# A VectorE clamp moved ahead of a key tile's last row maximum

## The diff under test

The loop over the two maxima of a slot is opened, and the clamp of slot 1 is issued between them: the order becomes slot 0 first and second maximum, slot 1 first maximum, clamp, slot 1 second maximum. The instructions, their operands and the semaphores are the same.

```diff
--- before.py
+++ after.py
@@ -708,9 +708,9 @@
             nc.vector.tensor_scalar(dl[:, side, n], dj[:, u, n], const[:, par, side, n:n + 1], EXP_MAX, ALU.add,
                                     ALU.min).then_inc(s["d_ready"], 1)
 
-        def dve_pair(dve, x, n, bank):
-
-            for ab in range(2):
+        def dve_pair(dve, x, n, bank, halves=range(2)):
+
+            for ab in halves:
                 dve.wait_ge(s["mx_ready"], 2 * PAIRN * x + 2 * n + ab + 1)
                 head, part = 2 * (n // MXU) + ab, n % MXU
                 nc.vector.tensor_reduce(mxp[:, head, part:part + 1], mx[:, (bank + ab) % MX_RING, :], AX.X,
@@ -764,16 +764,17 @@
                 for jt in range(NT):
                     for slot in range(2):
                         n = 2 * jt + slot + AHEAD
-                        if n < PAIRN and not last:
-                            dve_pair(dve, c + 1, n, step_bank(jt, slot))
-                        elif n >= PAIRN and more:
-                            dve_pair(dve, c + 2, n - PAIRN, step_bank(jt, slot))
-                        if slot == CLAMP_SLOT:
-                            g, k = R_AHEAD + (jt + D_AHEAD) // 2, (jt + D_AHEAD) % 2
-                            if g < 2 * UNITS:
-                                dve_d(dve, c, par, nth, g, k)
-                            elif not last:
-                                dve_d(dve, c + 1, 1 - par, nth + par, g - 2 * UNITS, k)
+                        for ab in range(2):
+                            if slot == CLAMP_SLOT and ab == 1:
+                                g, k = R_AHEAD + (jt + D_AHEAD) // 2, (jt + D_AHEAD) % 2
+                                if g < 2 * UNITS:
+                                    dve_d(dve, c, par, nth, g, k)
+                                elif not last:
+                                    dve_d(dve, c + 1, 1 - par, nth + par, g - 2 * UNITS, k)
+                            if n < PAIRN and not last:
+                                dve_pair(dve, c + 1, n, step_bank(jt, slot), (ab,))
+                            elif n >= PAIRN and more:
+                                dve_pair(dve, c + 2, n - PAIRN, step_bank(jt, slot), (ab,))
                         if n + 1 == PAIRN and not last:
                             dve_m(dve, c + 1, 1 - par, nth + par)
                         if jt == NT - 1 and slot == ACC_SLOT:
```

## The program it belongs to

```python
x = L0_attn_hidden_states                      # (1, 4096, 256)
# attention, on the layer-normed x
attn_scores = einsum('bihd,bjhd->bhij', q, k) / scale
logits = li[:, :, None, :] + lj[:, None, :, :] + rel_b   # three relations for each (query, key)
relation_probs = softmax(logits, axis=-1)
bias = einsum('bijk,hk->bhij', relation_probs, logical_bias)
attn_scores = attn_scores + gate * bias
attn_weights = softmax(attn_scores, axis=-1)
out = einsum('bhij,bjhd->bihd', attn_weights, v)
x = x + out @ Wo.T + bo
# then x + top-2 mixture of experts of layernorm(x)
```

## The kernel as it stood

| what | value |
|---|---|
| time, median of 3 | 4546.25 us (4544.65 to 4565.15) |
| the profiled execution, its own time and span | 4540.25 us, 4538.5 us |
| VectorE busy, share of the span | 3815.9 us, 84% |
| TensorE (matmul) busy | 3592.7 us, 79% |
| ScalarE busy | 3321.6 us, 73% |
| GpSimd busy | 2042.4 us, 45% |
| attention loop, 500 to 3000 us: VectorE busy | 2389.71 of 2500 us |
| the same stretch: ScalarE busy | 2242.26 of 2500 us |
| the same stretch: TensorE busy (matmul) | 2098.28 of 2500 us |
| the same stretch: GpSimd busy | 1260.45 of 2500 us |

### Its profile

How to read it: one execution, slowest core, us unless ns; L and a number is a source line. 1 busy time by engine, 2 the same in 40 slices (tenths; PEclk the granted TensorE clock), 3 DMA queues, 4 the chain that set the end, 5 groups by cost and what they waited for, 6 DMA issues and landing times. The chain is left out here.

```text
span 4538.5 us, 243862 instructions
## 1 busy us (share of the span) xinstructions
PE 3592.7 (79%) x106896; PEld 2680.9 (59%) x106896; DVE 3815.9 (84%) x6310; ACT 3321.6 (73%) x3946; POOL 2042.4 (45%) x1816
## 2 busy tenths in 40 slices
PE   7548888888888888888888888888888866399991
PEld 4306666666566666656666666666666655277771
DVE  4299999999899999999999999999999814277773
ACT  2008888988898898988898989999999961144440
POOL 0014445554454555544454555555555531533335
PEclk8659999999999999999999999999999996699996
DMA  5312222222222222222222222222222244344433
GB/s 105 73 38 68 67 68 68 71 70 66 65 70 67 67 69 70 66 67 68 66 70 67 71 69 68 68 70 66 75 64 70 67 120 140 121 151 147 154 127 120
DMA packets 368338, 371.66 MB, mean 82 GB/s; under 512 B 108416, under 2 KB 342272, under 8 KB 363296
## 3 DMA queue, kind: packets, MB, share of 16 engines
q1 hardware_dynamic: 358080, 338.08, 27.3%
q0 software_dynamic: 6144, 16.79, 1.2%
q10 hardware_dynamic: 3040, 0.98, 0.1%
HBM read 99.58 MB, written 46.40 MB: 32 GB/s over the span
## 5 line engine op out<-in xcount | busy, mean ns | idle before, releaser
L716 DVE TENSOR_REDUCE b_mxp<-b_mx 128x1 f32<-128x512 f32 x4096 | 2572.8, 679 | 126.5 <-PE b_mx L832 102.2
L690 ACT ACTIVATE b_pr<-b_sc 128x1024 f32<-128x1024 f32 x2048 | 1982.0, 1020 | 418.5 <-PE b_sc L813 399.8
L855 PE MATMUL b_acc<-b_pr,vp 128*32 128x128 f32 x32768 | 1141.4, 276 | 29.5 <-issue 27.1
L832 PE MATMUL b_mx<-kst,b_qt 64*128 64x512 f16 x4096 | 818.9, 393 | 413.1 <-DVE b_mxp L716 397.1
L855 PEld LDWEIGHTS b_acc<-b_pr,vp 128*32 128x32 f32 x32768 | 845.6, 110 | 287.4 <-issue 281.7
L613 POOL TENSOR_TENSOR b_ex<-b_ex 128x512 f32<-128x512 f32 x512 | 679.3, 1327 | 604.8 <-ACT b_ex L668 599.4
L801 PE MATMUL b_sc<-b_cm,b_rst 64*128 64x64 f16 x32768 | 765.8, 191 | 169.4 <-ACT b_pr L690 90.4
L801 PEld LDWEIGHTS b_sc<-b_cm,b_rst 64*128 64x128 f16 x32768 | 657.6, 95 | 338.1 <-ACT b_pr L690 147.0
L708 DVE TENSOR_SCALAR b_dl<-b_dj,b_const 128x512 f32<-128x512 f32 x1024 | 774.1, 758 | 67.9 <-ACT b_ex L668 39.2
L623 POOL CAST b_rhi<-b_ex 128x512 f16<-128x512 f32 x512 | 320.5, 626 | 1064.6 <-ACT b_ex L677 761.0
L813 PE MATMUL b_sc<-b_qt,kst 64*128 64x64 f16 x32768 | 686.4, 191 | 45.7 <-issue 42.0
(11 more groups left out here) (144 smaller groups left out, 1753.0 us busy)
## 6 DMA issues: line engine op xcount, KB each, us to landing
b_rst<-b_rhi SPq DMA_DIRECT2D x1024, 128.0 KB
b_rst<-b_rlo SPq DMA_DIRECT2D x512, 128.0 KB
c_w1r<-in_L_ffn_W_dram SPq DMA_DIRECT2D x23, 1024.0 KB, 4.9
c_w2r<-in_L_ffn_W_dram SPq DMA_DIRECT2D x23, 1024.0 KB, 4.9
expert_tokens<-c_zeros SPq DMA_DIRECT2D x23, 512.0 KB, 6.6
c_xb<-expert_tokens SPq DMA_DIRECT2D x23, 512.0 KB
expert_results<-c_y SPq DMA_DIRECT2D x23, 512.0 KB, 2.8
b_qt<-q_parts SPq DMA_DIRECT2D x64, 128.0 KB
```

Of the source, the lines that this page charges most:

```text
L690: nc.scalar.activation(pr[:, jt % 2, half, :], sc[:, half].rearrange("p a b -> p (a b)"), ACT.Exp).then_inc(s["p_ready"], 1)
L716: nc.vector.tensor_reduce(mxp[:, head, part:part + 1], mx[:, (bank + ab) % MX_RING, :], AX.X, ALU.max).then_inc(s["mx_used"], 1)
L832: pe.matmul(mx[:, (bank + ab) % MX_RING, :], qt[rows, slot4, pair, :], kst[rows, pair, j0:j0 + 512], start=True, stop=True).then_inc(s["mx ...
L855: ins = pe.matmul(acc[32 * (h % 4):32 * (h % 4) + 32, h // 4, :], vp[:, jt, VW * h:VW * h + 32], pr[:, jt % 2, h % 2].rearrange("p (a h i) ...
```

## Expected

The prediction took VectorE to set the pace in the attention loop, busy 2389.71 of 2500 us. Of 275 us of clamp excess it took 45%, 125 us, on the path: 4546 - 125 = 4421 us, range 4330 to 4525 us.

## Timing with the edit

The edit saved 2.7% of the run time.

The kernel went from 4551.01 us (median of 4, 4544.65 to 4565.15) to 4429.39 us (median of 4, 4426.0 to 4442.77): a ratio of 0.9731, 95% interval 0.9711 to 0.975. The profiled execution has a span of 4427.9 us against 4538.5 us.

A forecast was written before the change was run, and what follows sets the result against it.

The forecast's parts named there:

- The mechanism: VectorE's clamp, working SBUF to SBUF like GpSimd's sum, seems to wait until that sum is through: 1.44 us instead of 0.48.
- The place: On VectorE, the clamp one row maximum, about 0.62 us, earlier would be through by 2011.55, ahead of GpSimd's sum at 2011.57.
- the maximum which is put off: VectorE's row maximum now after the clamp: releases TensorE almost nowhere, as the next pair of banks waits for the one before.
- The sum: Clamp excess on VectorE, 0.27 us over 1024 tiles, is 275 us; 45% of it, 125 us, is on the path.
- The reason given for the missing half: Not all 275 us returns: ScalarE's share is 2.96 us of a tile, and VectorE's waits for matmuls of the maxima grow.
- The price of the strongest other way: Earlier clamp lands on GpSimd's cast and subtraction, mean clamp grows 0.1 us: about 4650 us; slower by over 0.5%: chance 0.08.

## Afterwards

### Why the prediction was right, and where its reasons were not

**The main cause.** VectorE's clamp was held by GpSimd's sum, and its new place takes it out of the sum's way. Before, 201 of 756 clamps in the middle of the loop ended right behind the sum, 0.27 to 0.30 us after it, for 1.32 us on average instead of 0.48; after, 15 of 780. With the old order kept and GpSimd's sum cut to 8 columns, the kernel took 4476 us where the change took 4491 and the kernel before 4562 on the same chip: with the hold gone, nothing of the gain is left for the order. (That kernel leaves out 504 of the sum's 512 columns.) The traces of before and after say the same: two tiles without a held clamp took 6.33 us on average in the old order and 6.34 us in the new, and 6.80 us with one held by the sum; 198 of 377 such pairs had one before, 15 of 389 after.

**The mechanism, the step that carried the prediction, held.** It was read from one tile, in which the clamp began 0.12 us behind the sum and ended 0.28 us behind its end. The Trainium skill, "SBUF — State Buffer", section "Who interferes with whom", says that GpSimd and an operation of VectorE that takes both of its port pairs contend for a shared pair: who issues first has it for the whole instruction, the other blocks. The trace agrees in both directions: the held clamps end 0.28 us behind the sum whenever they began, and where the clamp began 0.10 us ahead it took 0.47 us and the sum 1.50 us instead of 1.28:

```profile
2025.66 0.47 DVE L708 TENSOR_SCALAR b_dl<-b_dj,b_const 128x512 f32<-128x512 f32 x1
...
2025.76 1.50 POOL L613 TENSOR_TENSOR b_ex<-b_ex 128x512 f32<-128x512 f32 x1 [1.49 <-ACT b_ex L668]
```

Of the 168 clamps of before that began ahead of a sum and ran into it, 164 took no longer than undisturbed, and the sum took 1.41 us on average; the other four began at most 0.03 us ahead.

**The place held.** The prediction put the new clamp between 2011.07 and 2011.55 us, just ahead of the sum at 2011.57; in the trace after, clamps end 0.05 and 0.32 us before it, and behind the subtraction. It said that the maximum which is put off releases TensorE almost nowhere: TensorE's idle time before the matmuls of the maxima fell:

```profile
L832 PE MATMUL b_mx<-kst,b_qt 64*128 64x512 f16 x4096 | 818.9, 393 | 413.1 <-DVE b_mxp L716 397.1
...
L833 PE MATMUL b_mx<-kst,b_qt 64*128 64x512 f16 x4096 | 818.7, 392 | 172.5 <-DVE b_mxp L716 151.3
```

This fall comes with the short clamps and not with the place, as the old order with the sum of 8 columns has it too (153.9 us). In the session that ran both, the change has 187.0 us and that kernel 156.9, so the maximum that is put off costs TensorE no more than about 30 us.

**The sum held in the first session, its share in part by luck.** Forecast were 275 us of excess, 45% of it on the path, 125 us; measured were 253.6 us off the clamps and 122 us off the time (4551 to 4429 us), 48%. Of the rest, as it said, most went into VectorE's waits for the matmuls of the maxima, which rose from 126.5 to 221.6 us. But no row gave the 45%; it was chosen. In the trace before, a hold lengthened its clamp by 0.84 us and went with 0.47 us more for its pair of tiles, 56%, so the size is borne out there. In the later session the clamps took 529.3 us, 245 us less than in the one trace of before, and the time fell by 71 us, 29%.

**The reason given for the missing half failed.** The prediction named ScalarE's share, 2.96 us of a tile, as what would stop the gain. Pairs of tiles do run at 5.92 us, twice 2.96, in their best third. But with ScalarE's logarithm cut to 8 columns, 187 us less work, the changed kernel took 4491 us (0.9835 of before; the change itself 0.9845 in the other session), and ScalarE waited for scores instead. Only the fastest tenth of the pairs moved, from 5.91 to 5.82 us, near two of the clean tiles of 2.90 us that the prediction read; the median stayed (6.38 and 6.35 us). So ScalarE's share is a floor that most pairs do not reach. What the trace shows in its place are waits of VectorE and ScalarE for TensorE, and what makes TensorE late is open beyond its own unexplained stops.

**The price of the strongest other way is in doubt.** It said that a clamp that lands on the cast and the subtraction would make the kernel slower in proportion to its excess: 0.1 us more on the mean clamp, 4650 us. With the clamp put two maxima earlier than in the change, 247 of 758 clamps did end behind the subtraction. The mean clamp was 0.71 us there, a little less than before and not 0.1 us more, so the 4650 us themselves were not tried. In proportion, 40.8 us less of clamps than in the trace of before (733.3 against 774.1 us) would give about 4527 us from the 4567 us of that session; the kernel took 4501 us, 26 us less. A reason can be argued. In the old place the hold stood in a closed ring (sum, clamp, first maximum, bank, scores, exponentials, next sum), 6.55 us around, and the median pair of tiles took 6.54 us. In the other place only 5% of the pairs lie between 6.5 and 6.6 us, against 32% before, and VectorE is idle only 125.8 us before the maxima, where the change in the later session has 229.6 us in the same window; so part of the hold may fall into time in which VectorE would have waited. No run tried the ring by itself.

**The size depends on the session.** The same changed kernel took 4429 us in the first session (0.9731 of before, 0.9711 to 0.975) and 4491 us in a later one (0.9845, 0.9817 to 0.9873), while the kernel before differs by 0.2% between them. Both lie within the predicted range of 4330 to 4525 us. The chip may be the cause, but which chip the first session had is not on record.

### What to carry to other kernels

When an instruction of VectorE that should take the same time every time is sometimes three times as long, look what GpSimd does at its end: if its end follows a GpSimd instruction by a fixed time, moving it by half a microsecond in its engine's order can be enough, as here. To price such a hold before the change, sort the tiles of the trace by whether they met one and compare their times: here that gave 0.47 us for a pair of tiles, where the excess of the clamp was 0.84 us. Then follow what the held instruction releases; where a chain leads back to the instruction that holds it, as it seems to here, the hold may set the period of the loop. A gain read in one session should be taken again in another before its size is believed.

### What the runs showed of the hardware that was not expected

- The constancy of the release: in all the kernels traced, held clamps ended 0.27 to 0.30 us behind the GpSimd instruction, behind the sum, the cast, the subtraction and a fourth instruction (L604) alike.
- The difference between sessions: 4429 and 4491 us for one program (spans 4427.9 and 4483.4 us), at the same mean granted clock (0.943 and 0.944). Of the 55.5 us, 43 us stand between 500 and 3300 us in TensorE's rows as stops without a cause that the profile shows, 131.6 us in one session and 174.8 us in the other. The kernel before differs by only 11 us. That VectorE's long clamps hid such stops before, and that the faster kernel no longer does, would fit; no run of the kernel before was traced in the later session, so it isn't shown.
